# A transformer layer with a routed feed-forward part: one expert's weight loads moved behind the stores in SyncE's order, and matmuls without a reader in four of TensorE's waits

## The chip, the cores and the metric

The kernel is one program on one core of a Trainium2 chip. The metric is device time in microseconds of one execution. Engines are named TensorE (PE), VectorE (DVE), ScalarE (ACT), GpSimd (POOL) and SyncE (SP); SyncE does nothing here but issue transfers and wait.

## The reference, cut to what matters

```python
h = tokenizer(x)                              # 8 images -> 256 tokens of 192, three patch levels
h = concatenate([cls_tok, h])                 # 257 tokens per image, 2056 rows
h = h + long_convolution(layernorm(h))        # by Fourier transform, kernel from A, B, C, delta
h = h + experts(layernorm(h))
# experts(x):
p = softmax(x @ w_gate)                       # 8 experts
top_p, top_i = top_k(p, 2); top_p /= sum(top_p)
h1 = gelu(x @ w_fc[:, :, top_i])              # 192 -> 768
o = sum_k top_p[k] * (h1[k] @ w_proj[:, :, top_i[k]])   # 768 -> 192
```

## The kernel before, in words

Everything is written out by hand: each engine has its own list of instructions, and semaphores (`wait_ge`, `then_inc`) order them. The work goes through four stages. Tokenizer and convolution kernel come first. Then come Fourier transform, products and inverse transform, whose result is added to `h` (`h2_ready`, eight steps). In the third stage the second normalization gives x in four groups of tiles, `turn_x`, `logit_strips` and `logits_back` make the router's logits, and VectorE picks the two best experts of each row, ranks the rows by expert and works out `idx`: which row goes into which slot of 40 blocks of 128 rows, every block for one expert. In the fourth stage the 40 blocks run, one after the other.

A block i goes so: GpSimd gathers its 128 rows from `x_rows` in DRAM (`gather`, L621, five buffers, so five gathers are issued ahead); TensorE turns them (`turn_rows`, L1567); VectorE copies the result (`turned`, L1271); TensorE multiplies by the expert's first matrix (`up`, L1575, ten matmuls); ScalarE applies gelu (L871); TensorE turns the hidden rows (`turn_hidden`, L1598); ScalarE and VectorE copy them in two fp16 parts (L875, L1293); TensorE multiplies by the second matrix (`down`, L1585 and L1590); VectorE scales by the gate (L1286), GpSimd adds the rows into `out` (`scatter`, L630). TensorE issues up(i) ahead of down(i-1).

The weights are read in 24 units, three per expert (kinds 0 and 1 are parts of `w_fc`, kind 2 is `w_proj`); unit n belongs to expert n // 3. SyncE loads a unit into a staging room (`unit_loads_of`, L538, L541 with two halves, L543), ScalarE makes its high fp16 part (`high_parts`, L793), VectorE its low part (`low_parts`, L1077, semaphore `piece_low` counts them). Experts 0, 1, 3 and 6 share one room, so unit 9 is loaded when low part 3 is done, unit 10 when low part 4 is, unit 11 when low part 5 is. In VectorE's order low parts 3 and 4 come ahead of the choice of experts, low parts 5, 6 and 7 behind it, behind `idx` and `start_ready` and ahead of the first block's `turned`; 8, 9 and 10 come between the copies of blocks 0 and 1, and from unit 11 on two units go with each block.

SyncE's order around the change is: experts 0 and 1, expert 2, expert 3 (units 9, 10, 11), then `h` stored to `out` (three stores, L556 and L557, wait for `h2last_ready`), then the rows x with their gates stored to `x_rows` (three stores, L562 and L563, wait for `gates_ready`, which follows L1217, and `xlow_ready`), then experts 4 to 7. GpSimd gathers when `idx` is there and all three `x_rows` stores have landed (`x_out`).

Of the kernel before, what the change touches and what calls it, by code (L numbers as in the profile page):

```python
# [34 lines left out]
P = 128  # L35
B, CH, IMG = 8, 3, 64
# [149 lines left out]
def vit_layer(nc, t, out):  # L186

    with ExitStack() as ctx:
# [47 lines left out]
        ltri16 = sb("ltri16", [P, P], BF16)  # L236
        ones16 = sb("ones16", [P, P], BF16)
# [31 lines left out]
        u, _ = view(uroom, 0, [P, 2, B, D])  # L269
        h, _ = view(hroom, 0, [P, 2, B, D])  # L270
# [3 lines left out]
        w2, _ = view(uroom, 0, [48, GP, EMB])  # L274
# [50 lines left out]
        o_sb, _ = view(sroom, prod_at + 6144, [P, O_RING, D])  # L325
# [94 lines left out]
        vec_own = sem("vec_own")  # L420
# [61 lines left out]
            return a[:, 0:2 * B].rearrange("p (l b) -> p l b", l=2)[:, :, 2 * c:2 * c + 2]  # L482

        block = ctx.enter_context(nc.Block())


        @block.sync
        def _(sp):
            sp.dma_start(id2[:, :], t["id2"]).then_inc(idx_in, 16)
            sp.dma_start(id1[:, :], t["id1"]).then_inc(idx_in, 16)  # L490
            sp.dma_start(id0[:, :], t["id0"]).then_inc(idx_in, 16)

            for n, name in enumerate(("a_real", "a_imag", "b_mat", "c_mat")):
                for half in range(2):
                    sp.dma_start(ssm[NS * half:NS * half + NS, n, :], t[name]).then_inc(rates_in if n < 2 else ssm_in, 16)
            sp.dma_start(w2[:, :, :], t["w2"]).then_inc(tokw_in, 16)
            sp.dma_start(w1[:, :, :], t["w1"]).then_inc(tokw_in, 16)
            sp.dma_start(w0[:, :], t["w0"]).then_inc(tokw_in, 16)
            sp.dma_start(wf0[:, :], t["wf0"]).then_inc(tokw_in, 16)
            sp.dma_start(cls_row[:, :], t["cls"]).then_inc(tokw_in, 16)  # L500
            sp.dma_start(tb[:, :], t["tb"]).then_inc(tokw_in, 16)
            sp.dma_start(wf[:, :, :], t["wf"]).then_inc(tokw_in, 16)

            def bound_load(n):

                w = t["w_fc"] if n < BOUND_PIECES else t["w_proj"]
                flat = w.rearrange("a b -> (a b)").rearrange("(p n) -> p n", p=P)
                at = (n % BOUND_PIECES) * WC
                if n >= 4:
                    sp.wait_ge(bound_taken, n - 3)  # L510
                sp.dma_start(BOUND_ROOMS[n % 4], flat[:, at:at + WC]).then_inc(bound_in[n % 4], 16)

            for n in range(4):
                bound_load(n)
            for rows in (slice(0, ROW0), slice(ROW2, P)):
                sp.dma_start(tok[rows], t["interp"][rows].unsqueeze(1).broadcast_to([rows.stop - rows.start, B, L])).then_inc(
                    tokw_in, 16)
            sp.dma_start(last_col[:, :, :], t["last_interp"]).then_inc(tokw_in, 16)
            for n in range(4, 8):
                bound_load(n)  # L520
            sp.dma_start(fwd_k[:, :, :], t["fwd_k"]).then_inc(fk_in, 16)
            for n in range(8, 2 * BOUND_PIECES):
                bound_load(n)
            sp.dma_start(fwd[:, :, :], t["fwd"]).then_inc(four_in, 16)
            sp.dma_start(inv[:, :, :], t["inv"]).then_inc(four_in, 16)
            sp.wait_ge(gate_zero, 2)
            sp.dma_start(wga[:, 0:NE], t["w_gate"][0:P, :]).then_inc(four_in, 16)
            sp.dma_start(wgb[:, 0:NE], t["w_gate"][P:D, :]).then_inc(four_in, 16)

            def unit_loads_of(e):  # L530

                at = e * H
                for n in range(3 * e, 3 * e + 3):
                    before = [m for m in range(e) if UNIT_ROOM[m] == UNIT_ROOM[e]]
                    if before:
                        sp.wait_ge(piece_low, 3 * before[-1] + n % 3 + 1)
                    if n % 3 == 0:
                        sp.dma_start(unit_buffer(n), t["w_fc"][0:P, at:at + H]).then_inc(unit_in(n), 16)  # L538
                    elif n % 3 == 1:
                        for k in range(2):  # L540
                            sp.dma_start(unit_buffer(n)[D2 * k:D2 * k + D2], t["w_fc"][P:D, at:at + H]).then_inc(unit_in(n), 16)  # L541
                    else:
                        sp.dma_start(unit_buffer(n), t["w_proj"][:, e * HT * D:(e + 1) * HT * D]).then_inc(unit_in(n), 16)  # L543

            sp.wait_ge(bound_taken, 2 * BOUND_PIECES)
            sp.wait_ge(h_sb, 9)
            unit_loads_of(0)
            unit_loads_of(1)
            sp.wait_ge(uhat_ps, B)
            unit_loads_of(2)  # L550
            unit_loads_of(3)

            sp.wait_ge(h2_ready, B)
            sp.wait_ge(h2last_ready, 1)
            for lt in range(2):
                sp.dma_start(out[:, P * lt:P * lt + P, :].rearrange("b l d -> l b d"), h[:, lt]).then_inc(base_out, 16)  # L556
            sp.dma_start(out[:, NT, :], h_last[:, :]).then_inc(base_out, 16)  # L557
            rows = x_rows.rearrange("(b l) w -> l b w", b=B)
            sp.wait_ge(gates_ready, 1)
            sp.wait_ge(xlow_ready, B // 2 + 1)  # L560
            for lt in range(2):
                sp.dma_start(rows[P * lt:P * lt + P], xr[:, B * lt:B * lt + B, :]).then_inc(x_out, 16)  # L562
            sp.dma_start(rows[NT], xr[0:B, 2 * B, :]).then_inc(x_out, 16)  # L563
            sp.wait_ge(base_out, 48)
            sp.sem_inc(landed, 1)
            for e in range(4, NE):
                unit_loads_of(e)
            sp.wait_ge(x_out, 48)

            for i in range(NBLK):  # L570
                sp.wait_ge(row_in[i % O_RING], 16 * (i // O_RING + 1))
                sp.sem_inc(landed, 1)
# [311 lines left out]
        def _(dve):  # L884
# [346 lines left out]
            for n in range(2):  # L1231
# [5 lines left out]
            own.link(v.scalar_tensor_tensor(out=slt_f[:, :], in0=blk_f[:, :], scalar=-float(P), in1=pos_k,  # L1237
                                            op0=ALU.mult, op1=ALU.add))

            dve.wait_ge(iota_ready, 1)  # L1240
            blk_k, slt_k, ids_k = (a.rearrange("p (n k) -> p n k", n=2) for a in (blk_f[:, :], slt_f[:, :], ids16))
            own.link(v.tensor_tensor(ohb, bc(iota16[:, 0:NBLK], 1, 2), bc(blk_k, 2, NBLK), ALU.is_equal))
# [73 lines left out]
        @block.tensor  # L1316
        def _(pe):
            mm = nc.tensor.matmul
            pe.wait_ge(const_in, 16)

            pe.wait_ge(raw2_in, 32)
# [143 lines left out]
            def turn_x(c):  # L1465

                pe.wait_ge(x_ready, 4 * c + 4)
                if c == 1:
                    pe.wait_ge(h2_ready, 6)
                elif c:  # L1470
                    pe.wait_ge(lg_ready, c - 1)
                for m in range(4):
                    nc.tensor.transpose(ps[:, x_bank(c), m * P:(m + 1) * P], xp[:, c % 2, m, 0:P], ident)
                    ins = nc.tensor.transpose(ps[0:D2, x_bank(c) + 1, m * P:(m + 1) * P], xp[:, c % 2, m, P:D], ident)
                ins.then_inc(xt_ps, 1)

            def logit_strips(c):

                pe.wait_ge(xt_sb, c + 1)
                for k, (w, rows) in enumerate(((wga, P), (wgb, D2))):  # L1480
                    for m in range(4):
                        ins = mm(ps[TA * m:TA * m + TA, x_bank(c), 0:P], lhsT=w[:, :], rhs=xt[0:rows, k, m * P:(m + 1) * P],
                                 start=k == 0, stop=k == 1)
                ins.then_inc(strip_ps, 1)

            def logits_back(c):

                pe.wait_ge(strip_sb, c + 1)
                nc.tensor.transpose(ps[:, x_bank(c) + 1, 0:P], lgt, ident).then_inc(logit_ps, 1)
# [42 lines left out]
            pe.wait_ge(parts_sb, 1)  # L1532
            mm(ps[0:B, 3, 0:D], lhsT=C["strips"], rhs=last_parts, start=True, stop=True).then_inc(ylast_ps, 1)
            logit_strips(2)
            turn_x(3)
            pe.wait_ge(xlast_ready, 1)
            nc.tensor.transpose(ps[:, 2, 0:B], x_last[:, 0:P], ident[0:B, 0:B])
            nc.tensor.transpose(ps[0:D2, 3, 0:B], x_last[:, P:D], ident[0:B, 0:B]).then_inc(xt_ps, 1)
            logits_back(2)
            logit_strips(3)  # L1540
            pe.wait_ge(xt_sb, B // 2 + 1)
            mm(ps[0:B, 2, P:P + NE], lhsT=xt_last[:, 0], rhs=wga[:, 0:NE], start=True, stop=False)
# [6 lines left out]
            for j in range(TILES):  # L1549
                n = TILES - j  # L1550
                ins = mm(ps[:, 7, (j + 1) * NE:(TILES + 1) * NE], lhsT=ones16[:, :], rhs=bc(ohb16[:, j], 1, n),
                         start=False, stop=j == TILES - 1)
            ins.then_inc(rank_ps, 1)
            for k in range(2 * TILES):
                if k % TILES == 0:
                    pe.wait_ge(pick_ready, k // TILES + 1)
                ins = mm(ps[:, 0, 0:NBLK], lhsT=ohs[:, k // TILES, :, k % TILES], rhs=mvb[:, k // TILES, :, k % TILES],  # L1557
                         start=k == 0, stop=k == 2 * TILES - 1)
            ins.then_inc(slot_ps, 1)


            def turn_rows(i):
# [114 lines left out]
```

## Time and profile before

| What | Value |
|---|---|
| median of 3 runs | 364.41 us (363.84 to 364.67) |
| the profiled execution, its time | 364.76 us |
| its span | 363.0 us |
| mean granted clock of TensorE | 0.87 of full |
| busy: PE, DVE, ACT, POOL | 276.9, 226.1, 174.5, 183.2 us |
| TensorE's work between 160 and 180 us | none |

All times of rows are microseconds from the start of the span, of one execution; 1.8 us of its time lie outside the span. A row of the chain of work that ended last has start, length and what ran (SPq and POOLq are those engines' sequencers). A row of a timeline has start, length, engine, line, operation, output and inputs, sizes, a count, and in brackets the idle time before it and what ended it. A row of a table by stretch has the stretch and its length, then the busy time (and count) of the engines asked for, the clock granted to TensorE (1.00 is 2.4 GHz, 0.50 is 1.2 GHz), the busy share of the DMA engines and GB/s.

### The profile page before, as it was taken

To read this page: it belongs to the slowest core of one execution; us is meant where nothing else is said; L and a number is where in the kernel's file an instruction comes from. 1 tells how busy PE (TensorE), PEld (TensorE's weight loads), DVE (VectorE), ACT (ScalarE), POOL (GpSimd) and SP (SyncE) were. 2 spreads that over 40 slices of the span, in tenths; PEclk is the share of its full clock that TensorE was granted. 3 is DMA by queue.
4 is the path that set the end of the run, shared out by engine and by line. 5 is a ranking of instruction groups with operands and counts; after the bars stand their busy time and mean duration, and the time that the engine had idled before them with its cause. 6 is when DMAs were issued, how large, how long until landed. Compare 5 with 4: busy or idle time off the path is not lost.

```text
span 363.0 us, 7090 instructions
## 1 busy us (share of the span) xinstructions
PE 276.9 (76%) x2334; PEld 208.6 (57%) x2334; DVE 226.1 (62%) x531; ACT 174.5 (48%) x270; POOL 183.2 (50%) x151
## 2 busy tenths in 40 slices
PE   0529659989999993130059999999999999999970
PEld 0319347875555552120036777788788878878850
DVE  4999995066999967990047996454454445445430
ACT  5959952453702678400027884444444444344420
POOL 3888887732001254000312766666576666667431
PEclk9955666999999996555558999999999999999996
DMA  4993551814141502019966632314233332331300
GB/s 119 318 277 131 183 180 19 312 46 108 45 102 51 152 2 83 5 11 316 315 181 174 129 52 29 57 28 57 42 49 48 44 49 41 41 59 16 31 3 0
DMA packets 22815, 35.44 MB, mean 98 GB/s; under 512 B 5350, under 2 KB 16092, under 8 KB 22782
## 3 DMA queue, kind: packets, MB, share of 16 engines
q1 hardware_dynamic: 13406, 26.77, 24.5%
q0 software_dynamic: 9088, 7.65, 14.2%
q10 hardware_dynamic: 288, 0.57, 0.5%
q8 instruction: 22, 0.36, 0.4%
q14 instruction: 11, 0.09, 0.1%
HBM read 29.39 MB, written 7.16 MB: 101 GB/s over the span
## 4 chain that ended last, share of the span: by engine, by line
PE 59%; POOL 16%; DVE 7%; DMA 7%; issue 6%; SPq 2%; ACT 1%; POOLq 0%; DVEq 0%
PE ps L1575 19%; POOL sroom L590 11%; PE ps L1590 11%; PE ps L1598 7%; PE ps L1498 6%; PE ps L1585 5%; PE ps L1457 4%; POOL sroom L586 3%; DMA sroom<-x_rows,idx 2%; PE ps L1567 2%; DMA x_rows<-sroom 2%; DMA id_sb<-id 1%; DVE wroom L1077 1%; SPq L557 1%; PE ps L1557 1%
## 5 line engine op out<-in xcount | busy, mean ns | idle before, releaser
L630 POOL DMA_INDIRECT out<-sroom,idx x40 | 64.3, 1607 | 59.9 <-DVE sroom L1286 42.3
L1575 PE MATMUL ps<-wroom,sroom 128*128 x400 | 74.4, 335 | 2.4 <-issue 1.8
L871 ACT ACTIVATE sroom<-ps,wsc 128x768 f32<-128x768 f32 x40 | 36.1, 901 | 65.3 <-PE ps L1575 65.2
L621 POOL DMA_INDIRECT sroom<-x_rows,idx x40 | 43.2, 1079 | 46.9 <-DMA x_rows<-sroom 35.0
L1293 DVE SCALAR_TENSOR_TENSOR sroom<-ps,wsc,sroom 128x768 f16<-128x768 f32 x40 | 40.7, 1017 | 39.2 <-ACT sroom L875 39.2
L875 ACT ACTIVATE sroom<-ps,wsc 128x768 f16<-128x768 f32 x40 | 36.0, 901 | 50.3 <-PE ps L1598 50.3
L1575 PEld LDWEIGHTS ps<-wroom,sroom 128*128 128x128 f16 x400 | 39.2, 100 | 27.2 <-issue 7.0
L590 POOL DMA_INDIRECT sroom<-px,id_sb x32 | 42.1, 1317 | 9.8 <-issue 9.8
L1590 PE MATMUL ps<-wroom,sroom 128*128 x480 | 46.5, 247 | 0.1
L1590 PEld LDWEIGHTS ps<-wroom,sroom 128*128 128x128 f16 x480 | 37.4, 97 | 3.2 <-issue 0.5
L1286 DVE TENSOR_SCALAR sroom<-ps,gate 128x192 f32<-128x192 f32 x40 | 16.7, 417 | 31.1 <-PE ps L1590 29.7
L1598 PE MATMUL ps<-cst,sroom 128*128 128x128 f32 x240 | 33.5, 276 | 0.7 <-ACT sroom L871 0.7
L597 POOL TENSOR_TENSOR rstd<-veps,mhalf 128x2 f32<-128x2 f32 (+3 forms) x11 | 9.7, 878 | 47.6 <-DVE veps L990 47.6
L1567 PE MATMUL ps<-ident,sroom 128*128 128x128 f16 x120 | 13.6, 224 | 25.8 <-DMA sroom<-x_rows,idx 25.8
L1567 PEld LDWEIGHTS ps<-ident,sroom 128*128 128x128 f16 x120 | 10.2, 100 | 31.3 <-DMA sroom<-x_rows,idx 26.0
L1271 DVE COPY sroom<-ps 128x384 f16<-128x384 f16 x40 | 14.0, 349 | 22.8 <-PE ps L1567 22.7
L1585 PE MATMUL ps<-wroom,sroom 128*128 x240 | 26.6, 246 | 1.1 <-ACT sroom L875 1.1
L1598 PEld LDWEIGHTS ps<-cst,sroom 128*128 128x128 f32 x240 | 26.9, 143 | 0.9 <-ACT sroom L871 0.9
L1457 PE MATMUL ps<-uroom,fwd_sb 128*128 128x384 f32 x64 | 21.5, 489 | 0.8 <-DVE sroom L1107 0.8
L1498 PE MATMUL ps<-sroom,inv_sb 128*128 128x384 f32 x64 | 21.5, 488 | 0.0
L1585 PEld LDWEIGHTS ps<-wroom,sroom 128*128 128x128 f16 x240 | 19.5, 98 | 1.7 <-issue 1.3
L1457 PEld LDWEIGHTS ps<-uroom,fwd_sb 128*128 128x128 f32 x64 | 12.0, 190 | 9.7 <-DVE sroom L1107 1.4
(269 smaller groups left out, 456.5 us busy)
## 6 DMA issues: line engine op xcount, KB each, us to landing
stage<-w_fc SPq DMA_DIRECT2D x5, 512.0 KB, 7.9
stage<-w_proj SPq DMA_DIRECT2D x5, 512.0 KB, 4.5
stage<-w_proj SPq DMA_DIRECT2D x4, 576.0 KB, 5.2
uroom<-w_fc SPq DMA_DIRECT2D x4, 512.0 KB, 8.6
uroom<-w_proj SPq DMA_DIRECT2D x4, 512.0 KB, 4.3
x_rows<-sroom SPq DMA_DIRECT2D x2, 800.0 KB
sroom<-w_fc SPq DMA_DIRECT2D x4, 384.0 KB, 3.7
sroom<-w_fc SPq DMA_DIRECT2D x8, 192.0 KB, 4.3
```

The costliest lines, as they stand in the source:

```text
L590: nc.gpsimd.indirect_dma_start(raw0[:, half, g * B * 3:(g + 1) * B * 3], None, t["px0"], bass.IndirectOffsetOnAxis(ap=id0[:, half * GP + g ...
L621: nc.gpsimd.indirect_dma_start(xs[:, r, :], None, x_rows, bass.IndirectOffsetOnAxis(ap=idx[:, i:i + 1].bitcast(U32), axis=0), bounds_check ...
L630: nc.gpsimd.indirect_dma_start(out_rows, bass.IndirectOffsetOnAxis(ap=idx[:, i:i + 1].bitcast(U32), axis=0), o_sb[:, i % O_RING, :], None, ...
L871: nc.scalar.activation(hs[:, par].rearrange("p (k n) -> p k n", k=2), ps[:, 0:2, 0:H // 2], ACT.Gelu_apprx_tanh, scale=fc_back).then_inc(h ...
L875: nc.scalar.activation(hh[:, par].rearrange("p (k n) -> p k n", k=2), ps[:, 2:4, 0:H // 2], ACT.Copy, scale=h_scale).then_inc(hh_ready, 1)
L1293: v.scalar_tensor_tensor(out=hl[:, par].rearrange("p (k n) -> p k n", k=2), in0=ps[:, 2:4, 0:H // 2], scalar=h_scale, in1=hh[:, par].rearr ...
L1457: ins = mm(ps[:, 2 * f + k, 0:2 * D], lhsT=fwd[:, m, kt * P:(kt + 1) * P], rhs=u[:, m, 2 * c:2 * c + 2, :], start=m == 0, stop=m == 1)
L1498: ins = mm(ps[:, y_bank(c) + lt, 0:2 * D], lhsT=inv[:, kt, lt * P:(lt + 1) * P], rhs=yhat[:, kt, 2 * c:2 * c + 2, :], start=kt == 0, stop= ...
L1575: ins = mm(ps[:, half, 0:H // 2], lhsT=x3[:, par, x * P:(x + 1) * P], rhs=fc16[:, bass.ds(e * H + (w * N_FC + half * (H // 2)), H // 2)], ...
L1585: mm(ps[:, 5 + par, 0:D], lhsT=hh[:, par, k * P:(k + 1) * P], rhs=pj16[:, bass.ds(e * HT * D + (N_PJ + k * D), D)], start=k == 0, stop=False)
L1590: ins = mm(ps[:, 5 + par, 0:D], lhsT=hidden[:, par, k * P:(k + 1) * P], rhs=pj16[:, bass.ds(e * HT * D + k * D, D)], start=False, stop=k = ...
L1598: ins = nc.tensor.transpose(ps[:, 2 + k // 3, (k % 3) * P:(k % 3 + 1) * P], hs[:, par, k * P:(k + 1) * P], ident)
```

## The change: what it does

SyncE's loads for expert 3 are split. Units 9 and 10 are issued behind the three stores of `h`, unit 11 behind the three stores to `x_rows`. TensorE gets a helper `beside(n)` that issues n matmuls of 128x128 by 128 columns in bf16 on two tables of constants; nothing reads what they write to bank 1. It is called four times: 18 ahead of `turn_x(3)`, behind a wait for `h2_ready` at 8; 10 ahead of `logit_strips(3)`; 20 ahead of the matmuls of L1557, behind a wait for the instruction that writes `slt_f` (L1237); 50 behind those matmuls, ahead of the first block.

```diff
+        marks = {}
-            def unit_loads_of(e):
+            def unit_loads_of(e, kinds=range(3)):
                 at = e * H
-                for n in range(3 * e, 3 * e + 3):
+                for n in [3 * e + kind for kind in kinds]:
...
             unit_loads_of(2)
-            unit_loads_of(3)
             sp.wait_ge(h2_ready, B)
             sp.wait_ge(h2last_ready, 1)
             for lt in range(2):
                 sp.dma_start(out[:, P * lt:P * lt + P, :].rearrange("b l d -> l b d"), h[:, lt]).then_inc(base_out, 16)
             sp.dma_start(out[:, NT, :], h_last[:, :]).then_inc(base_out, 16)
+            unit_loads_of(3, (0, 1))
             rows = x_rows.rearrange("(b l) w -> l b w", b=B)
             sp.wait_ge(gates_ready, 1)
             sp.wait_ge(xlow_ready, B // 2 + 1)
             for lt in range(2):
                 sp.dma_start(rows[P * lt:P * lt + P], xr[:, B * lt:B * lt + B, :]).then_inc(x_out, 16)
             sp.dma_start(rows[NT], xr[0:B, 2 * B, :]).then_inc(x_out, 16)
+            unit_loads_of(3, (2,))
             sp.wait_ge(base_out, 48)
...
+            marks["blocks"] = own.n
             dve.wait_ge(iota_ready, 1)
...
+            def beside(n):
+                for _ in range(n):
+                    mm(ps[:, 1, 0:P], lhsT=ones16[:, :], rhs=ltri16[:, :], start=True, stop=True)
...
             logit_strips(2)
+            pe.wait_ge(h2_ready, B)
+            beside(18)
             turn_x(3)
...
             logits_back(2)
+            beside(10)
             logit_strips(3)
...
             ins.then_inc(rank_ps, 1)
+            pe.wait_ge(vec_own, marks["blocks"])
+            beside(20)
             for k in range(2 * TILES):
...
             ins.then_inc(slot_ps, 1)
+            beside(50)
```

## Rows read from the trace of the kernel before

**Rows 1.** SyncE's own waits: us in total, times, longest
```profile
SPq L543 <- DVE wroom L1077: 36.3, 5, 19.1
```

**Rows 2.** The chain that ended last, 158 to 198 us
```profile
158.82 0.20 DVE idx L1261
...
160.52 1.34 DVE wroom L1077
161.87 0.33 SPq L543
...
162.31 0.41 SPq L556
...
166.71 0.66 SPq L562
...
169.30 6.77 DMA x_rows<-sroom
...
176.96 7.04 DMA sroom<-x_rows,idx
...
184.59 0.37 DVE sroom L1271
...
185.09 3.40 PE ps L1575 x10
188.51 0.91 ACT sroom L871
...
191.04 3.00 PE ps L1575 x10
...
196.58 1.80 PE ps L1575 x10
```

**Rows 3.** Timeline of VectorE, 135 to 188 us
```profile
135.91 0.35 DVE L1141 TENSOR_TENSOR h_last<-h_last,sroom 8x192 f32<-8x192 f32 x1
...
138.87 2.79 DVE L1077 SCALAR_TENSOR_TENSOR wroom<-sroom,wsc,wroom 128x768 f16<-128x768 f32 x2
...
148.89 0.30 DVE L1217 TENSOR_TENSOR sroom<-rt 128x136 f32<-128x136 f32 x1
...
157.98 0.18 DVE L1253 CAST blk_ei<-blk_e 128x40 int32<-128x40 f32 x1
...
161.76 1.94 DVE L1077 SCALAR_TENSOR_TENSOR wroom<-uroom,wsc,wroom 128x768 f16<-128x768 f32 x2
...
186.46 1.94 DVE L1077 SCALAR_TENSOR_TENSOR wroom<-sroom,wsc,wroom 128x768 f16<-128x768 f32 x2
```

**Rows 4.** The gathers of L621: duration in ns (min/median/max), and issue to landing
```profile
L621 POOL DMA_INDIRECT sroom<-x_rows,idx x40: 997/1046/1808, 177.0 to 336.2; - x40
...
DMA to landing us min/median/max: 2.1/2.8/6.1
```

**Rows 5.** Timeline of TensorE, 44 to 159 us
```profile
44.73 1.91 PE L1335 MATMUL ps<-stage 128*128 128x128 bf16 x16
...
61.15 1.09 PE L1335 MATMUL ps<-uroom 128*128 128x128 bf16 x16
...
137.18 0.33 PE L1473 MATMUL ps<-cst,sroom 128*128 128x128 f32 x1 [1.35 <-ACT sroom L813]
...
139.44 0.65 PE L1482 MATMUL ps<-sroom,wga 128*32 128x128 f32 x8 [0.71 <-ACT sroom L830]
...
155.37 2.84 PE L1557 MATMUL ps<-sroom 128*128 128x40 f16 x34 [6.52 <-DVE sroom L1246]
```

**Rows 6.** By stretch: PE, PEld, DVE, ACT, POOL busy, TensorE's granted clock, DMA
```profile
136.00:138.00 2.00, 0.82 (x7) 0.82 (x8) 1.24 (x5) 1.97 (x5) 0.55 (x1) 1.00 0.00 0
...
139.00:140.00 1.00, 0.56 (x8) 0.20 (x8) 1.00 (x1) 0.75 (x4) 1.00 (x2) 0.50 0.03 8
...
192.00:194.00 2.00, 2.00 (x11) 1.03 (x10) 2.00 (x2) 0.76 (x1) 0.00 (x0) 0.62 0.03 6
```

**Rows 7.** The page's DMA issues: KB each, us to landing
```profile
stage<-w_proj SPq DMA_DIRECT2D x4, 576.0 KB, 5.2
```

## The prediction

> **What bounds the kernel now.** I read the chain of work that ended last first, then SyncE's waits, then the timelines of VectorE and TensorE around the hole that the chain shows, then busy time and clock by stretch.
>
> The fourth stage is a matter of TensorE alone from about 197 us on: up, turn, down follow each other, so what starts the blocks earlier by some time ends the kernel earlier by that time. The question is therefore what starts the first block. The chain answers it [rows 2]: the indices are ready at 158.82 + 0.20 = 159.02, but the first gather starts at 176.96, since the stores to x_rows have landed only at 169.30 + 6.77 = 176.07. Those stores were issued at 166.71 behind the stores of h (162.31), behind unit 11's load (L543, 161.87), and that load waited for low part 5, which VectorE makes behind all of the routing (160.52 to 161.86). SyncE's waits say it again: L543 waited up to 19.1 us for VectorE's L1077 [rows 1]. What the stores themselves needed was there long before: h_last was final at 135.91 + 0.35 = 136.26, and the gates at 148.89 + 0.30 = 149.19 [rows 3]. So two stores that were ready 26 and 17.5 us earlier stand behind one load that nobody needs before the first block.
>
> **The stores' order.** The stores of h are now issued at about 136.3. In the profile of before the way from the first of them (162.31) to the first store to x_rows (166.71) was 4.4 us of SyncE's time, so units 9 and 10 come up at about 140.7. Their own waits, low parts 3 and 4, end at 138.87 + 2.79 = 141.66 [rows 3]. So SyncE is free at about 142.8 and waits for the gates until 149.2: the wait that was put ahead of the x_rows stores has 6 us to spare. The data of units 9 and 10 stand behind 1.6 MB of stores of h in the queue, some 5 us at the rate below; only ScalarE's high parts 9 and 10 read them, and its next work after those is the first gelu at 166 or later, so this costs nothing; with that cover gone it would be those 5 us.
>
> The x_rows stores are issued at 149.2. When will they have landed? From the first issue at 166.71 to landing at 176.07 took 9.4 us, with the stores of h and unit 11 still in the queue ahead of them. That is the upper bound: 158.6. For the lower one, from 162.31 to 176.07 3.8 MB moved (sizes from the shapes: unit 11 0.59, h 1.58, x_rows 1.64), 0.28 MB per us; the 1.64 MB alone are 5.9 us, which gives 155.1. Both lie ahead of 159.02. So the first gather waits for the indices now: 159.02 plus the same 0.89 us that lay between release and start before (176.07 to 176.96) is 159.91, 17.05 us earlier.
>
> **The first gather.** It took 7.04 us from start to landing, beside loads and stores that filled the queues [rows 2]. Over the 40 gathers issue to landing is 2.8 in the median and 2.1 at least, after about 1.05 of the instruction itself [rows 4]: 3.1 to 3.9 us on quiet queues. Now the stores are done, and unit 11 is issued at 161.9 as before, when most of this gather's packets are under way. I take 4.2, near the quiet end, with 3.1 and 7.04 as bounds: landed at 164.1 (163.0 to 167.0).
>
> **Up to block 0.** Landing (184.00) to the first matmul of up (185.09) was 1.09 us; the three transposes run at the full clock now (below), so 0.9. VectorE has low parts 5, 6, 7 ahead of its copy; they end at 161.76 + 1.94 = 163.70 [rows 3], just ahead of the landing. Up(0) starts at 165.0 and not at 185.09: 20.1 us. From the bounds of the gather alone, 17.1 to 21.1.
>
> **The extra matmuls.** One of them costs what L1335 shows for the same shape [rows 5]: 16 in 1.91 us at the half clock and 16 in 1.09 at the full clock, the last one's drain of about 0.2 included, so 0.11 and 0.055 each. Eighteen of them are 1.0 us at full clock in a gap of 1.35 us (TensorE waits for x of the last group until 137.18). Ten are 0.55 at full, 1.1 at half clock in a gap of 0.71 (until 139.44); up to 0.4 us late, and what follows there, the last logits, has over a microsecond until VectorE is through with low part 4 and two memsets. Twenty are 2.2 us at half clock from 152.2 on, and the matmuls of L1557 start only at 155.37. Fifty start at about 158.2 and end between 161.1 and 163.7, ahead of the gather's landing at 164.1; if it landed at 163.0, they would cost 0.7. So none of the 98 lies on the chain as I see it; all of them in the open at 0.11 would be 10.8 us.
>
> What do they give? Ahead of idx, next to nothing: L1557 could run faster, but VectorE, which waits for it, is itself busy until 157.98 + 0.18 = 158.16, and starts L1257 at 158.25. It is at most 0.1 us. In the first blocks there is more. The granted clock fell to 0.50 by 139 us, after a stretch in which TensorE worked 0.82 of 2 us, and was 0.50 until 193.5, after work without a gap from 189.46 on [rows 6]. So up(0), its hidden turn and up(1) ran at half: 3.40 and 3.00 us against 1.80 for up(2) [rows 2]. Now TensorE works without a gap from 155.4 to the end of the fifty, at least 5.7 us against the 4 us that came ahead of the rise at 193.5, so I take the clock as full there; then it stands idle for 1 to 3 us until the first rows turn. I take it that the clock holds over that.
>
> TensorE: the Trainium skill, page "TensorE: Matmul & The Clock Gate", section "What's actually happening", says that the clock is full after sustained work and goes back to half after an idle stretch; the trace's fall and rise agree. By the row at half the first blocks would cost 3.3 us more, by the one at full nothing; that is the third rival below.
>
> **From block 0 to block 2, walked through.** With up(0) from 165.0 to 166.8, gelu (0.91) and the hidden turn end at about 168.6. VectorE went from its copy (184.59) to the end of low parts 8, 9, 10 (186.46 + 1.94 = 188.40) in 3.81 us, which was hidden under a slow up(0). Now the copy starts at 164.5, the low parts end at 168.3, and the copy for block 1 with its release (0.50, as 184.59 to 185.09) lets up(1) start at 168.8: later than TensorE could, by 0.2. Against 191.04 that is 22.2 us. Up(1) then takes 1.80 and not 3.00, which makes 23.4 at up(2). Unit 11 is issued at 161.87 as before and lands about 5.2 us later [rows 7], at 167.1, and ScalarE wants it at 167.7, behind its first gelu. That is tight but hidden; the wait that is next in line is this one.
>
> The sum: 17.05 + 3.05 (a faster gather and transposes) + 2.1 (hidden turn and up(0) at full clock, cut by VectorE's low parts) + 1.2 (up(1)) = 23.4. From the profiled execution's 364.76 that leaves 341.4; the median of the runs is 0.35 lower than that execution, so 341.0 from there. I say 341.3.
>
> **Rivals.**
> First, gather and loads in each other's way. Before, the gathers ran beside a full queue and took 7.04. Now units 11 to 16, 2.8 MB, are issued from 161.9 on, some 10 us of the queue at 0.28 MB per us, just when the first five gathers and ScalarE's first needs fall together. If the first gather takes 7.04, up(0) starts 2.8 us later; if unit 11 takes 8 us, block 0's second half is 2 us later. Against it: the first gather is issued 2 us ahead of the loads. It gives 343 to 345.
>
> Second, VectorE and GpSimd. Low parts 3 and 4 took 2.79 us for two, beside GpSimd's subtractions, and two of the same size 1.94 with GpSimd idle [rows 3]; one gather took 1.81 and not 1.05 [rows 4]. Before, low parts 5 to 7 ran with GpSimd idle; now the first five gathers are issued beside them, and beside 8 to 10. At 0.8 more for each low part the first copy is at 166.1 and not 164.5, the second 4.0 later: 345.3. The Trainium skill, page "SBUF — State Buffer", section "Who interferes with whom", says that a VectorE instruction with two inputs from SBUF and a GpSimd instruction that reads SBUF block each other whole; the trace's low parts 3 and 4 agree. For the gathers, the rows show only the one long issue, and low parts that ran beside gathers after 199 us kept their length.
>
> Third, the clock falls in the last gap, or the rise comes late. Up(0), turn and up(1) are at half: 20.1 us saved, 344.7.
>
> Fourth, the change does not do what it says: something else holds the x_rows stores, or they land later than 159.0, at the slow end and more. Each microsecond costs one; at 5 us late, 346.
>
> Fifth, the other side: the weight units. The blocks now run 20 us ahead, while a unit is loaded only when its room is free, and block 8 waits for all 24. It becomes slower than before if the last units come over 23 us later than the blocks want them. Their loads take 5.2 us, and the rooms free themselves with the blocks' own progress, nine units (4.5 blocks, near 20 us) ahead. I see nothing that would stretch 5 us to 28; then it would be 366.
>
> **How the numbers follow.** The likeliest case (0.52) is 341.3, its own range 340.2 to 342.6. First rival 0.14, second 0.09, third 0.20, fourth 0.03, fifth 0.02. The range goes from 339.8 (gather at its shortest, 1.1 less, and a little from the clock) to 346.0, which takes in the first three rivals. What a measurement of this kernel can tell from no change is about 0.2%, 0.7 us: all cases but the last lie far beyond it. Faster 0.97, same 0.01, slower 0.02.
>
> **What the profile after would show.** SyncE issues the stores of h at 136, the x_rows stores at 149, unit 11 at 162. GpSimd's first gather is released by VectorE's idx and not by a DMA, at 160. Up(0) starts near 165, up(1) near 169 and up(2) near 173, each ten matmuls in 1.8 us, with a granted clock of 1.00 from about 160 on. From there to the end nothing differs. I am wrong if the first gather is released by x_rows, if one of the first two ups takes over 3 us, or if a block before the eighth waits for a DMA of weights.

## The result and the profile after

The changed kernel takes 343.09 us (median of 4 runs, 342.25 to 344.21) against 364.12 beside it (4 runs): a ratio of 0.9425, interval 0.9386 to 0.9463. It ran twice more on other chips, at 343.44 (6 runs, ratio 0.9437, interval 0.9394 to 0.9479) and 342.77 (6 runs, 0.9402, interval 0.9375 to 0.9429). All 16 runs lie between 342.0 and 346.2, with a median of 343.0. So the change is worth about 21 us. The forecast was 341.3: 1.8 too low, inside its range of 339.8 to 346.0 and outside the 340.2 to 342.6 that the likeliest case was given.

The profiled execution of the changed kernel took 342.25, its span is 340.4 us and its mean granted clock 0.917. Its SyncE, as a timeline (start, length, engine, line, what is issued):

```profile
135.71 1.05 SPq L556 DMA_DIRECT2D out<-hroom  x2
136.80 1.34 SPq L557 DMA_DIRECT2D out<-h_last  x1
140.09 0.36 SPq L539 DMA_DIRECT2D sroom<-w_fc  x1
...
148.62 1.00 SPq L563 DMA_DIRECT2D x_rows<-sroom  x2
149.66 1.36 SPq L564 DMA_DIRECT2D x_rows<-sroom  x1
161.26 0.35 SPq L544 DMA_DIRECT2D stage<-w_proj  x1
```

The stores to x_rows went out at 148.6 instead of 166.7 [rows 2], unit 11 (L544) as before at 161.3. The table by stretch shows when the stores' data had moved: the queues fall silent ahead of 156.

```profile
154.00:155.00 1.00, 0.23 (x3) 0.24 (x4) 1.00 (x2) 0.00 (x0) 0.00 (x0) 0.50 0.59 180
155.00:156.00 1.00, 1.00 (x16) 1.00 (x15) 1.00 (x2) 0.00 (x0) 0.00 (x0) 0.50 0.00 0
```

So some 3 us are left until the indices. GpSimd's first gather is released by the indices, VectorE's L1264, and no longer by a store. The chain that ended last now has the indices and the gathers where it had the stores [rows 2]:

```profile
158.21 0.21 DVE idx L1264
...
159.22 0.33 POOL sroom L623
...
160.63 6.36 DMA sroom<-x_rows,idx
...
175.92 7.89 DMA sroom<-x_rows,idx
183.81 0.05 issue
183.85 0.34 PE ps L1582 x3
```

There are two waits for a gather in it: the one for block 1, started at 160.63, and the one for block 5, started at 175.92. What starts block 0 is VectorE, whose low parts 6 and 7 stand ahead of its copy of the first rows:

```profile
161.15 1.94 DVE L1079 SCALAR_TENSOR_TENSOR wroom<-uroom,wsc,wroom 128x768 f16<-128x768 f32 x2
163.01 0.35 DVE L1274 COPY sroom<-ps 128x384 f16<-128x384 f16 x1
```

TensorE's timeline shows what the waits cost, with the starts of up (L1590) of blocks 0, 1, 2, 5 and 8:

```profile
157.42 4.73 PE L1326 MATMUL ps<-ltri,ones 128*128 128x128 bf16 x50
162.61 0.34 PE L1582 MATMUL ps<-ident,sroom 128*128 128x128 f16 x3 [0.45 <-issue]
163.50 1.80 PE L1590 MATMUL ps<-wroom,sroom 128*128 x10 [0.56 <-DVE sroom L1274]
167.03 0.34 PE L1582 MATMUL ps<-ident,sroom 128*128 128x128 f16 x3 [1.73 <-DMA sroom<-x_rows,idx]
...
168.63 1.80 PE L1590 MATMUL ps<-wroom,sroom 128*128 x10 [0.60 <-issue]
...
173.03 1.80 PE L1590 MATMUL ps<-wroom,sroom 128*128 x10 [0.29 <-issue]
...
187.06 1.80 PE L1590 MATMUL ps<-wroom,sroom 128*128 x10 [0.41 <-issue]
...
199.87 1.79 PE L1590 MATMUL ps<-wroom,sroom 128*128 x10
```

In the kernel before, up of block 8 stands here:

```profile
222.62 1.79 PE L1575 MATMUL ps<-wroom,sroom 128*128 x10
```

From there to the end of the span it is 140.4 us before and 140.5 us after, and 140.3 to 140.5 in every profile below. So what these kernels differ by lies ahead of block 8, and the profiles can be read in short intervals that leave out the front part's own scatter (the indices are there anywhere from 158.4 to 160.0 in the profiles). The table is in us from the start of the instruction that writes idx; its row "as forecast" is worked out from the prediction's sum.

| profile | up(0) | up(1) | up(2) | up(8) | its time |
|---|---|---|---|---|---|
| before | 26.3 | 32.2 | 37.8 | 63.8 | 364.76 |
| as forecast | 6.2 | 10.0 | 14.3 | 40.4 | 341.4 |
| changed | 5.3 | 10.4 | 14.8 | 41.7 | 342.25 |
| changed, second chip | 5.3 | 10.5 | 16.4 | 42.7 | 343.58 |
| changed, third chip | 5.3 | 10.6 | 14.9 | 41.8 | 342.08 |
| matmuls_only | 26.0 | 32.1 | 37.7 | 64.0 | 364.93 |
| order_only | 6.6 | 12.5 | 16.8 | 44.2 | 344.98 |
| fifty_only | 5.3 | 10.4 | 16.4 | 42.5 | 344.35 |
| unit11_only | 5.3 | 10.3 | 14.7 | 41.6 | 342.81 |
| gather_first | 5.3 | 10.7 | 15.1 | 41.4 | 342.28 |
| loads_held | 5.3 | 9.7 | 14.6 | 45.0 | 345.79 |
| fillers_in_pauses | 5.3 | 10.9 | 15.3 | 43.1 | 344.28 |
| gather_first_and_fillers | 5.3 | 10.2 | 16.3 | 42.6 | 343.16 |
| loads_held_gather_first | 5.4 | 9.8 | 14.5 | 44.3 | 345.00 |
| held_first_and_fillers | 5.3 | 9.7 | 14.6 | 42.2 | 342.83 |

### The profile page after: what moved, and what is told of

It is laid out like the page before. It is cut to its first block, busy times and chain, and to the rows that moved or that the text cites. A ratio compares the mean times of both kernels' runs of the same rounds, so it can differ in the third digit from the quotient of the medians.

```text
span 340.4 us, 7286 instructions
## 1 busy us (share of the span) xinstructions
PE 280.4 (82%) x2432; PEld 214.9 (63%) x2432; DVE 225.9 (66%) x531; ACT 174.5 (51%) x270; POOL 186.7 (55%) x151
## 3 DMA queue, kind: packets, MB, share of 16 engines
q0 software_dynamic: 9088, 7.65, 14.6%
## 4 chain that ended last, share of the span: by engine, by line
PE 57%; POOL 17%; DMA 8%; DVE 8%; issue 6%; ACT 1%; POOLq 0%; SPq 0%; DVEq 0%
PE ps L1590 16%; POOL sroom L592 12%; PE ps L1605 10%; PE ps L1613 7%; PE ps L1507 6%; PE ps L1600 5%; PE ps L1466 5%; DMA sroom<-x_rows,idx 4%; POOL sroom L588 4%; DMA out<-sroom,idx 2%; PE ps L1582 2%; DMA id_sb<-id 1%; DVE wroom L1079 1%; PE ps L1571 1%; PE ps L1409 1%
## 5 line engine op out<-in xcount | busy, mean ns | idle before, releaser
L1590 PE MATMUL ps<-wroom,sroom 128*128 x400 | 71.6, 326 | 3.3 <-issue 2.7
L623 POOL DMA_INDIRECT sroom<-x_rows,idx x40 | 46.4, 1161 | 29.8 <-DVE idx L1264 17.9
L873 ACT ACTIVATE sroom<-ps,wsc 128x768 f32<-128x768 f32 x40 | 36.1, 902 | 42.6 <-PE ps L1590 42.5
L1590 PEld LDWEIGHTS ps<-wroom,sroom 128*128 128x128 f16 x400 | 38.1, 98 | 26.5 <-issue 5.1
L1605 PE MATMUL ps<-wroom,sroom 128*128 x480 | 46.5, 247 | 0.2 <-DVE sroom L1296 0.2
L1613 PE MATMUL ps<-cst,sroom 128*128 128x128 f32 x240 | 32.7, 273 | 0.0
L1600 PE MATMUL ps<-wroom,sroom 128*128 x240 | 26.8, 246 | 1.1 <-ACT sroom L877 1.1
L1507 PEld LDWEIGHTS ps<-sroom,inv_sb 128*128 128x128 f32 x64 | 11.9, 190 | 8.1 <-issue 0.7
```

The source lines that it names most:

```text
L623: nc.gpsimd.indirect_dma_start(xs[:, r, :], None, x_rows, bass.IndirectOffsetOnAxis(ap=idx[:, i:i + 1].bitcast(U32), axis=0), bounds_check ...
L873: nc.scalar.activation(hs[:, par].rearrange("p (k n) -> p k n", k=2), ps[:, 0:2, 0:H // 2], ACT.Gelu_apprx_tanh, scale=fc_back).then_inc(h ...
L1507: ins = mm(ps[:, y_bank(c) + lt, 0:2 * D], lhsT=inv[:, kt, lt * P:(lt + 1) * P], rhs=yhat[:, kt, 2 * c:2 * c + 2, :], start=kt == 0, stop= ...
L1590: ins = mm(ps[:, half, 0:H // 2], lhsT=x3[:, par, x * P:(x + 1) * P], rhs=fc16[:, bass.ds(e * H + (w * N_FC + half * (H // 2)), H // 2)], ...
L1600: mm(ps[:, 5 + par, 0:D], lhsT=hh[:, par, k * P:(k + 1) * P], rhs=pj16[:, bass.ds(e * HT * D + (N_PJ + k * D), D)], start=k == 0, stop=False)
L1605: ins = mm(ps[:, 5 + par, 0:D], lhsT=hidden[:, par, k * P:(k + 1) * P], rhs=pj16[:, bass.ds(e * HT * D + k * D, D)], start=False, stop=k = ...
```

## The experiments

**The two parts of the change, one by one.** In the first, SyncE has its new order and none of the 98 matmuls; in the second, the other way round.

```diff
 # order_only
-            pe.wait_ge(h2_ready, B)
-            beside(18)
...
-            beside(10)
...
-            pe.wait_ge(vec_own, marks["blocks"])
-            beside(20)
...
-            beside(50)
 # matmuls_only
             unit_loads_of(2)
+            unit_loads_of(3)
...
-            unit_loads_of(3, (0, 1))
...
-            unit_loads_of(3, (2,))
```

> SyncE's new order alone, none of the 98 extra matmuls. Theory (the order gives the start, the matmuls give the clock of the first blocks): the first gather starts at about 159 to 160 as in the changed kernel, but up of block 0 and of block 1 take 3.4 and 3.0 us at a granted clock of 0.50, so it is 2.5 to 3.5 us slower than the changed kernel: 345 to 346.5, ratio to before 0.948 to 0.952. Rival (the matmuls give nothing, since VectorE's low parts and the second gather set the start of block 1 anyway): 342 to 343.5, ratio 0.94 to 0.944.

> The 98 extra matmuls with SyncE's order of before. Theory: they end 20 us ahead of the first block, the clock falls back to 0.50 in the hole and up of blocks 0 and 1 run at half again: 364 +- 0.5, same. Rival (the matmuls change the routing part or the end of the kernel by themselves): 361 to 363.

Order alone: 344.04 (5 runs, 343.23 to 344.98), ratio 0.9449 (0.9421 to 0.9477). Matmuls alone: 365.16 (12 runs), ratio 1.0026 (1.0006 to 1.0046). The order gives some 20 of the 21 us. The matmuls by themselves give nothing, as expected; they cost 0.1 to 0.5%, and the profile doesn't show where (its blocks start as before's do, its span is 363.0 as well). With the order they are worth 0.5 to 1 us in the medians (344.04 against 343.57 and 343.05 for fifty_only and unit11_only below, which ran beside it), less than the 2.5 to 3.5 expected, and the intervals overlap. The median of 344.04 lies between what the theory and what the rival expected. TensorE in the profile of order_only:

```profile
164.22 0.50 PE L1576 MATMUL ps<-ident,sroom 128*128 128x128 f16 x3 [6.11 <-DMA sroom<-x_rows,idx]
165.27 3.38 PE L1584 MATMUL ps<-wroom,sroom 128*128 x10 [0.54 <-DVE sroom L1274]
168.44 0.53 PE L1576 MATMUL ps<-ident,sroom 128*128 128x128 f16 x3
169.64 0.88 PE L1607 MATMUL ps<-cst,sroom 128*128 128x128 f32 x6 [0.67 <-ACT sroom L873]
171.22 1.80 PE L1584 MATMUL ps<-wroom,sroom 128*128 x10 [0.70 <-issue]
```

```profile
168.00:170.00 2.00, 1.33 (x9) 0.77 (x7) 1.16 (x4) 1.32 (x2) 0.00 (x0) 0.66 1.01 277
170.00:172.00 2.00, 1.30 (x10) 0.78 (x9) 0.45 (x1) 2.00 (x3) 0.00 (x0) 1.00 1.04 373
```

The last numbers are the clock, the DMA share and GB/s. Only up(0) ran at half; the clock rose between 168 and 170, and the hidden turn and up(1) were at full. In the kernel before both ups ran at half [rows 2]. The 1.6 us by which up(0) is longer are partly hidden, too: the rows of block 1 are there when it ends (168.44, without a wait), where the changed kernel waits 1.73 us for them. Of the 2.5 us that this profile is behind the changed kernel's at up(8), 1.3 lie ahead of up(0), as its first gather took 4.4 us and not 2.8; 0.8 lie between up(0) and up(1). So without the extra matmuls the half clock doesn't always cost the 3.3 us that the kernel before shows.

**Which of the matmuls, and which of the loads.**

```diff
 # fifty_only: the new order, and of the four groups the last alone
-            pe.wait_ge(h2_ready, B)
-            beside(18)
...
-            beside(10)
...
-            pe.wait_ge(vec_own, marks["blocks"])
-            beside(20)
 # unit11_only: all matmuls, units 9 and 10 where they were
             unit_loads_of(2)
+            unit_loads_of(3, (0, 1))
...
-            unit_loads_of(3, (0, 1))
```

> New order, and of the extra matmuls only the fifty behind those of L1557. Theory: the three groups ahead of the indices give nothing on the chain, and TensorE works without a gap from 155 on anyway: equal to the changed kernel within its own spread, 342.2 to 344.2. Rival (the earlier groups decide how early the clock rises): more of its runs are among the slow ones or all are, 344 to 346.

> All extra matmuls; units 9 and 10 stay ahead of the stores of h, only unit 11 goes behind the x_rows stores. Theory (unit 11's wait for low part 5 is all that held the stores): the stores of h go out at about 142 instead of 136, the x_rows stores at 149 behind them, landed by about 156, still ahead of the indices: same as the changed kernel, 342.2 to 344.2. Rival (the stores of h and x_rows then pile up and land behind the indices): each us past 159 costs one, 344 to 347.

The first gives 343.57 (5 runs, ratio 0.9438, 0.9411 to 0.9465), the second 343.05 (5 runs, 0.9435, 0.9405 to 0.9465): both are in the changed kernel's spread. With units 9 and 10 left in place, the stores of h are issued at 142.9 and those to x_rows at 149.2, and up(0) comes 5.3 us after the indices, like the changed kernel's. So unit 11's wait for low part 5 is all that held the stores. The three groups ahead of the indices can't be told from nothing.

**The changed kernel again, for its spread.**

> The changed kernel once more, for its spread: four runs gave 342.3, 342.3, 343.9 and 344.2 with mean granted clocks of 0.917, 0.922, 0.908 and 0.903. Theory (in some executions the clock falls once in the pauses of the first blocks or rises late): the same two groups again, and the longer runs have the lower clock. Rival (the spread has to do with transfers): no order between clock and time.

> The changed kernel, run beside the next three. Theory and rival alike: 342 to 344.5, with one or the other of the first two ups long (over 3 us) in some executions.

343.44 (342.01 to 346.15) and 342.77 (342.08 to 343.05). The two groups of the theory did not come again. The profile on the second chip caught one thing that happens in some executions: up(1) at 3.35 us.

```profile
167.25 0.34 PE L1582 MATMUL ps<-ident,sroom 128*128 128x128 f16 x3 [1.60 <-DMA sroom<-x_rows,idx]
169.00 3.35 PE L1590 MATMUL ps<-wroom,sroom 128*128 x10 [0.75 <-issue]
174.99 1.80 PE L1590 MATMUL ps<-wroom,sroom 128*128 x10 [0.34 <-issue]
```

```profile
166.00:168.00 2.00, 0.75 (x9) 0.76 (x9) 1.53 (x4) 1.73 (x2) 1.70 (x2) 1.00 1.06 286
168.00:170.00 2.00, 1.25 (x7) 0.52 (x6) 1.00 (x3) 1.71 (x2) 0.02 (x1) 0.69 1.00 348
170.00:172.00 2.00, 2.00 (x8) 0.99 (x7) 1.56 (x2) 0.01 (x1) 0.00 (x0) 0.50 1.07 313
172.00:174.00 2.00, 2.00 (x25) 1.83 (x24) 1.41 (x4) 1.62 (x2) 0.00 (x0) 0.95 1.02 259
```

The clock fell between 168 and 170, after a stretch in which TensorE worked 0.75 of 2 us (it waited 1.60 for the second gather), and was back at full within 4 us. That is 1.6 us, the whole distance between this profile and the other two at up(2). At up(8) 1.0 of it is left, as block 5 then waits less for its gather. The fifty_only profile has the same (3.21 us at 170.2). That such a pause is enough for a fall is not so: the clock stayed at 1.00 behind a wait of 1.73 us in the changed kernel's first profile, and behind one of 2.05 us in that of gather_first, in which TensorE worked 0.12 of the 2 us from 166 on:

```profile
167.88 0.34 PE L1582 MATMUL ps<-ident,sroom 128*128 128x128 f16 x3 [2.05 <-DMA sroom<-x_rows,idx]
```

Over the 16 runs the mean clock doesn't order the times well enough to say how many had such a fall: 344.28 had 0.912, and 342.71 had 0.909.

**The gather of block 5, and fillers.** GpSimd issued it at 175.9, behind the scatter of block 0, though its buffer had been free since 163.6.

```diff
 # gather_first
             for i in range(NBLK):
-                scatter(i)
                 if i + XS_RING < NBLK:
                     pool.wait_ge(gate_seen, 2 * i + 2)
                     gather(i + XS_RING)
+                scatter(i)
 # fillers_in_pauses
+            def beside(n, bank=1):
...
+            beside(10, 7)
             up(0, e_before, 0)
+            beside(16, 7)
             turn_rows(1)
```

> Changed kernel, with GpSimd's gather for block i+5 ahead of the scatter of block i. Theory (block 5 starts late because its gather is issued behind the first scatter, at 175.9, into full queues and takes 7.9 us): the gather goes out at about 168, block 5 no longer waits, 0.7 to 1.5 us faster than the changed kernel run beside it. Rival (the queues are the limit, and the gather or other transfers are as late as before): no change, or slower where the scatters come late.

> Changed kernel, with 10 more matmuls without a reader ahead of up of block 0 and 16 behind it, into bank 7, where TensorE waited 0.56 us for VectorE's copy and 1.73 us for the second gather. Theory (the longer of the runs come from the clock falling in those pauses): the runs draw together at 342.3, mean clock 0.915 or more. Rival (they come from a late rise ahead of block 0): the spread stays, or it is 0.3 us slower from the fillers' own time.

> Both edits together. Theory: they add up, about 341.3 with little spread. Rival: each finds the other's wait in its place, and it is no better than the better of the two.

Medians, beside the changed kernel's 343.44 on that chip: 343.46 (ratio 0.9426, 0.9391 to 0.9461), 343.37 (0.9427, 0.9392 to 0.9463) and 342.71 (0.9411, 0.9375 to 0.9447). All four intervals overlap, and neither the 342.3 with little spread nor the 341.3 of the theories came. The profile of gather_first does show its mechanism: the gather starts at 168.5, and block 5 follows block 4 after 4.6 us where it was 5.1.

```profile
166.67 1.55 POOL L623 DMA_INDIRECT sroom<-x_rows,idx  x1 [0.30 <-issue]
168.52 1.00 POOL L623 DMA_INDIRECT sroom<-x_rows,idx  x1 [0.30 <-issue]
```

```profile
182.70 1.80 PE L1590 MATMUL ps<-wroom,sroom 128*128 x10 [0.33 <-issue]
...
187.30 1.80 PE L1590 MATMUL ps<-wroom,sroom 128*128 x10 [0.49 <-issue]
```

But from the indices to up(8) it gained 0.3 us, where 0.7 to 1.5 were expected. The two profiles with fillers have the clock at 1.00 from 164 to 178. Their runs spread over 1.3 and 2.6 us, the changed kernel's three sets over 2.0, 4.1 and 1.0, so a smaller spread is not shown. And the profiled execution of fillers_in_pauses took 344.28 all the same, with up(8) at 43.1 where the changed kernel's first profile has 41.7. There the gather for block 5 took 8.71 us and not 7.89, and the one for block 1 took 6.82 and not 6.36:

```profile
182.92 1.80 PE L1590 MATMUL ps<-wroom,sroom 128*128 x10 [0.27 <-issue]
185.85 0.34 PE L1582 MATMUL ps<-ident,sroom 128*128 128x128 f16 x3 [1.14 <-DMA sroom<-x_rows,idx]
...
189.15 1.80 PE L1590 MATMUL ps<-wroom,sroom 128*128 x10 [0.43 <-issue]
```

In that of gather_first_and_fillers it was the gather for block 2, with 8.80 us, and up(2) came 6.0 us after up(1) and not 4.4. So longer executions come from gathers that happen to take longer, too, and not from the clock alone.

**Are the weight loads what slows the gathers?** SyncE holds the loads of experts 4 to 7 until the gather for block 1 has landed.

```diff
             sp.sem_inc(landed, 1)
+            sp.wait_ge(xs_in[1], 16)
             for e in range(4, NE):
                 unit_loads_of(e)
```

> Changed kernel, but SyncE issues the loads of experts 4 to 7 only when the gather for block 1 has landed. Theory (those loads, issued from 161.7 on, are what makes the second gather take 6.4 us and hold block 1 by 1.7 us): the second gather lands 3 to 4 us after its start, at about 164.5, up of block 1 starts about 3.8 us after up of block 0 and not 5.1, and no block before the eighth waits for a load: 1 us faster than the changed kernel. Rival (unit 11's load and the other gathers are enough, or GpSimd's own longer issue is the cause): block 1 starts as late as before. Second rival: unit 12 then comes too late for ScalarE (wanted 10.6 us after the indices) and gives the gain back in block 0's second half or in block 1.

> Loads held as in the run before, and the gather for block i+5 ahead of the scatter of block i. Theory: both waits go, the span from indices to up of block 8 is 1.5 us shorter than the changed kernel's 41.7, if the clock does not fall. Rival: the loads, now later, take the place of the gathers in the queues, and block 5 or 6 waits as before.

> The same with the 26 matmuls in the pauses of block 0. Theory: without the wait for the second gather the pause that they fill is short, and they cost up to 0.3 us; the clock stays full. Rival: they still prevent a fall, and the median is lowest of the four.

Held alone it is 345.01 (6 runs, 0.9446, 0.9413 to 0.9478), beside 342.77 for the changed kernel on that chip: 2.2 us slower, and none of its runs is as short as the changed kernel's longest. With the gather first 344.12 (0.9424, 0.9389 to 0.9459), with the fillers too 342.73 (0.9399, 0.9364 to 0.9434). At block 1 loads_held did in part what its theory said: the second gather took 4.67 us and not 6.36, TensorE didn't wait for it, and block 1 started 4.4 us behind block 0 and not 5.1. The 3.8 of the theory was not reached. Then the second rival took it all back. With the gather first it was 44.3 us from the indices to up(8), where 1.5 less than 41.7 was expected. With the fillers too it was 42.2, and the clock stayed at 1.00 there; its median is the lowest of the four, but by 0.04 us only from the changed kernel's, which is nothing. ScalarE, loads_held:

```profile
169.96 0.94 ACT L796 ACTIVATE wroom<-hroom,wsc 128x768 f16<-128x768 f32 x1 [1.31 <-DMA hroom<-w_fc]
...
172.20 0.93 ACT L796 ACTIVATE wroom<-hroom,wsc 128x768 f16<-128x768 f32 x1 [0.52 <-DMA hroom<-w_fc]
...
176.79 1.25 ACT L796 ACTIVATE wroom<-hroom,wsc 128x1152 f16<-128x1152 f32 x1 [2.86 <-DMA hroom<-w_proj]
```

And TensorE, loads_held, with up of blocks 2 and 3:

```profile
173.28 1.80 PE L1591 MATMUL ps<-wroom,sroom 128*128 x10 [0.67 <-issue]
178.88 0.88 PE L1614 MATMUL ps<-cst,sroom 128*128 128x128 f32 x6 [2.15 <-ACT sroom L874]
180.43 3.09 PE L1591 MATMUL ps<-wroom,sroom 128*128 x10 [0.67 <-issue]
```

ScalarE's high parts now wait for units 12, 13 and 14, by 2.86 us at most; gelu stands behind them in its order, TensorE waits for that, and the clock fell in the pause, so that up(3) took 3.09 us. So loads that give way to the gathers by 4 us are late themselves. In the profile that has the fillers as well, up(3) took 1.80. The fillers stand in block 0, though, well ahead of that pause, and the intervals overlap; that they are the cause is not shown.

No version is shown to be faster than the changed kernel.

## Why the prediction was right, and where its terms were off

Point by point:
- What bounds it. The stores behind unit 11 were the cause: unit11_only has the whole gain with that one load moved. Right.
- The x_rows stores were to be issued at 149.2 and to land between 155.1 and 158.6. They were issued at 148.6 and their traffic ended near 155. Right, at the quiet end.
- The first gather. The estimate was 4.2 us. It started at 159.22 and had landed before TensorE was through with the fifty matmuls (162.15 at the latest), so it took under 3.0. In gather_first it took 2.8, in order_only about 4.4. The term was too long by more than 1.2 us. It was also the wrong bound: with the rows there this early, VectorE's low parts 5 to 7 hold its copy until 163.01, 4.8 us after the start of idx. They do so in ten of the twelve profiles of the new order, and up(0) comes at 5.3 in all ten, though the three transposes start anywhere from 3.8 to 4.4. (The other two are order_only, and loads_held_gather_first by 0.1.) The prediction saw these low parts end "just ahead of the landing"; they came last, and up(0) came 5.3 us after idx and not 6.2.
- From up(0) to up(1), a term with no price. The prediction had 3.8 us. In the three kernels with the loads held, where TensorE doesn't wait for the rows of block 1, it is 4.4. From the start of the hidden turn to up(1) it is 1.58 us in the kernel before, at half clock, and also 1.58 in order_only at full clock (1.42 to 1.62 in all profiles of the new order); the prediction let up(1) follow a hidden turn of about 0.9. The profile gives no releaser for this gap ("issue"). In the program TensorE reads `blk_units` and `blk_ei` there to learn the next block's expert; that this is what takes the time is not shown. So 0.6 of the 1.3 us between 3.8 and 5.1 are this term, and no gather.
- The second gather. This is the wait that was missed inside the sum: I had VectorE's low parts set the start of block 1, and said that they end at 168.3. They ended at 166.8 (up(0) was earlier), but block 1's rows came only at 166.98, 6.36 us after their gather's start, and TensorE waited 1.73 us. The first rival, gather and loads in each other's way, had the mechanism; it was given to the first gather, and it struck the second. loads_held shows that the loads cause it: held back, the wait is gone. That is worth some 0.7 us. The early up(0) and the late up(1) nearly cancel: up(2) at 14.8 and not 14.3.
- "From there to the end nothing differs". This failed by 0.8 us: from up(2) to up(8) it is 26.8 and not 26.0. The gather for block 5 waited behind the first scatter, met full queues and took 7.89 us. (In after_again and fifty_only, where the clock had fallen before, it is 26.3 and 26.2.) Before, the loads of units 11 to 16 had run in the 20 us hole; now they run beside the blocks. The DMA share says so: 1.03 to 1.11 in the stretches of 4 to 5 us from 165 to 184 in the changed kernel.
- The clock. The term for it, 3.3 us, was mis-sized: the order without matmuls is 0.5 to 1 us slower in the medians, as the clock then rises during block 0 in its profile. With them it was 0.50 until 160 and 0.71 from 160 to 162, not 1.00 from 160 on, and still early enough for up(0). The third rival had 0.20, and its fall was seen in one of three profiles of the changed kernel, at 1.6 us and not 3.3, since only up(1) was struck. That is one of the prediction's own signs of being wrong, an up of over 3 us; the other two, a first gather released by `x_rows` and a block ahead of the eighth that waits for weights, did not come.
- The rest. The profiled execution is 0.85 us above its sum: the indices came 0.6 earlier than in the kernel before, up(2) 0.5 and up(8) another 0.8 later against them, and some 0.2 lie behind. The median of all runs is 1.8 above the forecast. For the other 0.9 or so the profiles name two things that some executions have, a fall of the clock (1.0 us at up(8) in after_again) and gathers that take longer (1.4 us at up(8) in fillers_in_pauses, with the clock full); how often each comes is not shown. 343.1 lies outside the likeliest case's own 340.2 to 342.6 and inside the first rival's 343 to 345, so the range held because it took in the rivals.
- The extra matmuls lie on no chain: the fifty ended at 162.15, VectorE freed its copy at 163.0. Right with the order; in the old order they cost 0.1 to 0.5% at a place that no profile here shows.
- The Trainium skill's page "TensorE: Matmul & The Clock Gate" (section "What's actually happening") has the clock go back to half after idle time. The traces agree only in part: it fell behind a wait of 1.60 us in after_again, and stayed full behind those of 1.73 and 2.05 us in the changed kernel and gather_first.
- VectorE against GpSimd. The low parts kept their length beside the gathers (1.94 for two, as in [rows 3]), so the second rival did not come about. GpSimd's gather instructions grew instead, by about half, and neither side blocked the other whole; see below.

## What to carry to other kernels

Read a queue that only issues transfers as a list of who stands behind whom: a load that nobody needs soon, with a wait of its own, should never stand ahead of stores that the next stage starts with. When a hole of 20 us closes, ask what had run in it unnoticed. Here it was nearly 3 MB of weight loads, which then met the first gathers; that took back about one microsecond and a half, and pushing the loads away took back more. Ask too which of several waits will end last once the long one is gone: here it was VectorE's low parts at block 0 and a gather at block 1, the other way round than forecast. Matmuls without a reader are worth what the clock costs in the very stretch that follows, which should be measured without them before it is counted.

## What the runs showed of the hardware

GpSimd's gather instruction takes 1.00 us with VectorE idle (the second to fifth of the kernel before, from 178.36 to 183.27, at a DMA share of about 1.0) and 1.48 to 1.56 beside VectorE's low parts (two inputs in SBUF). The first of each kernel takes 1.10; in the changed kernel low part 5 starts at 159.82, while it runs. Of its first five:

```profile
159.22 1.10 POOL L623 DMA_INDIRECT sroom<-x_rows,idx  x1 [17.90 <-DVE idx L1264]
160.63 1.48 POOL L623 DMA_INDIRECT sroom<-x_rows,idx  x1 [0.30 <-issue]
162.41 1.55 POOL L623 DMA_INDIRECT sroom<-x_rows,idx  x1 [0.30 <-issue]
...
166.13 1.55 POOL L623 DMA_INDIRECT sroom<-x_rows,idx  x1 [0.31 <-issue]
```

In gather_first the sixth, at 168.52, took 1.00 again, while VectorE had only its short gate instructions; so did the fourth in order_only, from 164.78 on, with VectorE in its copy and gate instructions until 165.31. And a gather of 100 KB took from 2.8 us, start to landing, on queues that were silent when it started, to 8.8 us beside loads from SyncE's queue at a DMA share of 1.0.
